# Zero-padding the bias rows of the convolutions and the gate to 128 partitions

### Which function is being tuned?

```python
def _conv1x1(x, w, b):
    return jnp.einsum('oc,bchw->bohw', w, x) + b[None, :, None, None]
...
fuse_Query = _conv1x1(FQ, Wq, bq).reshape(B, C, H * W)
...
fuse_Value = _conv1x1(fuse, Wv, bv)
return fuse_Value + fuse_Value * mask
...
logits = x @ gate_w + gate_b
probs = jax.nn.softmax(logits, axis=-1)
idx = jnp.argmax(probs, axis=-1)
...
x = x + _L0_conv_ref(_ln_c(x), ...)   # FQ is a high-pass filter of the normed image
t = _to_tokens(x)
t = t + _L0_ffn_ref(_ln_t(t), ...)    # one of 8 experts for each token, 256 -> 1024 -> 256
```

### What was edited?

The tiles of the convolutions' biases and of the ones against them, and the gate's two, now have 128 partitions. The host hands in arrays of 128 rows, of which the first two (the first one for the gate) hold the bias and the others zeros. The matmuls contract over all 128 rows. The ones are 1.0 in every row. The bias input grows from 4 KB to 256 KB, the gate's from 128 B to 16 KB. The bytes on each partition stay the same.

```diff
--- before.py
+++ after.py
@@ -123,11 +123,11 @@
         query_scope.close()
         gate1 = sb("gate1", [P, 2 * KC * C], F32, one)
         wv_hl = sb("wv_hl", [P, 2, KC, C], F32R, one)
-        biases = sb("biases", [2, 2, C], F32R, one)
-        ones2 = sb("ones2", [2, P], F32R, one)
+        biases = sb("biases", [P, 2, C], F32R, one)
+        ones2 = sb("ones2", [P, P], F32R, one)
         bias_scope = ExitStack()
-        bias_raw = sb("bias_raw", [2, 2, C], F32, bias_scope)
-        bias_hi = sb("bias_hi", [2, 2, C], F32R, bias_scope)
+        bias_raw = sb("bias_raw", [P, 2, C], F32, bias_scope)
+        bias_hi = sb("bias_hi", [P, 2, C], F32R, bias_scope)
         bias_scope.close()
         m8 = sb("m8", [P, E * NT], F32, one)
         pick = sb("pick", [P, CT, E], F32, one)
@@ -159,8 +159,8 @@
         eps = sb("eps", [P, 2], F32, one)
         std = [sb(f"std{b}", [P, CT], F32, one) for b in range(2)]
         qs = sb("qs", [P, 6, KC], F32, one)
-        gb_row = sb("gb_row", [1, CT * E], F32, one)
-        ones1 = sb("ones1", [2, P], F32, one)
+        gb_row = sb("gb_row", [P, CT * E], F32, one)
+        ones1 = sb("ones1", [P, P], F32, one)
         tri = sb("tri", [P, P], BF16, one)
         ones_b = sb("ones_b", [P, P], BF16, one)
         iota_e = sb("iota_e", [P, CT, E], F32, one)
@@ -1162,7 +1162,7 @@
                 if past(k, 1):
                     pe.wait_ge(routed, (k - 1) * ROUTED + 2)
                 uT = work_uc[2 + m % 2]
-                pe.matmul(banks[:, 6, 0:CT * E], ones1[0:1, :], gb_row[:, :], start=True, stop=False)
+                pe.matmul(banks[:, 6, 0:CT * E], ones1[:, :], gb_row[:, :], start=True, stop=False)
                 for j in range(CT):
                     for u in range(KC):
                         last = pe.matmul(banks[:, 6, j * E:(j + 1) * E], uT[:, u, j * P:(j + 1) * P], gate_col[:, u, :],
@@ -1321,6 +1321,14 @@
     return fwd, inv
 
 
+def on_rows(row, n):
+
+
+    out = np.zeros((P,) + row.shape[1:], row.dtype)
+    out[:n] = row
+    return out
+
+
 def kernel(**inputs):
     import concourse.bacc as _bacc
     from concourse.bass_utils import run_bass_kernel_spmd as _run
@@ -1331,8 +1339,8 @@
     arrays = {
         "x": a["x"].reshape(C, HW),
         "wT": np.concatenate([a[c + "Wq"].T, a[c + "Wv"].T], 1),
-        "b_qv": np.tile(np.stack([a[c + "bq"], a[c + "bv"]])[None], (2, 1, 1)),
-        "gate_w": a[f + "gate_w"], "gate_b": np.tile(a[f + "gate_b"], CT).reshape(1, CT * E),
+        "b_qv": on_rows(np.stack([a[c + "bq"], a[c + "bv"]])[None], 2),
+        "gate_w": a[f + "gate_w"], "gate_b": on_rows(np.tile(a[f + "gate_b"], CT)[None], 1),
         "w1": a[f + "w1"], "w2": a[f + "w2"],
         "b12T": np.concatenate([a[f + "b1"].reshape(E, KF, P).transpose(2, 0, 1).reshape(P, E * KF),
                                 a[f + "b2"].reshape(E, KC, P).transpose(2, 0, 1).reshape(P, E * KC)], 1),
```

### What does the profiler show before the change?

How to read it: one execution, slowest core, us unless ns; L and a number is a source line. 1 busy time by engine, 2 the same in 40 slices (tenths; PEclk the granted TensorE clock), 3 DMA queues, 4 the chain that set the end, 5 groups by cost and what they waited for, 6 DMA issues and landing times.

```text
span 1135.7 us, 16410 instructions
## 1 busy us (share of the span) xinstructions
PE 989.4 (87%) x5068; PEld 824.4 (73%) x5068; DVE 717.9 (63%) x1444; ACT 586.5 (52%) x962; POOL 359.6 (32%) x254
## 2 busy tenths in 40 slices
PE   4555779999999999699989989899899898999654
PEld 4554537777888888588878878788787787888544
DVE  6887934557666775346667566666676566765643
ACT  6885344543343344266645655566466465655323
POOL 1030044433457775413133223331333233322200
PEclk8776959999667686699999999999999999999866
DMA  5369970001111111521232032212320323100099
GB/s 153 114 197 232 270 248 14 17 7 38 35 44 58 50 43 44 151 53 40 67 73 81 3 90 74 72 40 70 73 81 26 90 73 86 41 5 18 1 314 352
DMA packets 58253, 100.59 MB, mean 89 GB/s; under 512 B 6266, under 2 KB 37038, under 8 KB 58062
## 3 DMA queue, kind: packets, MB, share of 16 engines
q1 hardware_dynamic: 38936, 50.91, 16.1%
q0 software_dynamic: 13664, 38.93, 12.1%
q10 hardware_dynamic: 5590, 10.02, 2.3%
HBM read 51.48 MB, written 53.47 MB: 92 GB/s over the span
## 4 chain that ended last, share of the span: by engine, by line
PE 76%; issue 7%; DVE 5%; ACT 5%; DMA 5%; ACTq 1%; POOL 0%; DVEq 0%; POOLq 0%; SPq 0%
PE banks L1212 22%; PE banks L1229 21%; PE banks L1127 13%; PE banks L1064 5%; PE banks L1129 4%; PE banks L1168 4%; DMA out_dram<-planar 3%; ACT work L517 3%; PE banks L1245 2%; PE banks L1119 2%; PE banks L1196 2%; DVE qT L774 1%; DVE work L766 1%; ACT planar L668 1%; DMA ut<-in_inv 1%
## 5 line engine op out<-in xcount | busy, mean ns | idle before, releaser
L1229 PE MATMUL banks<-h_hl,w_hl 128*128 128x480 f32 x1152 | 286.4, 385 | 20.6 <-DVE y L987 20.6
L1212 PE MATMUL banks<-x_hl,w_hl 128*128 128x480 f32 x1152 | 295.1, 392 | 0.1
L981 DVE TENSOR_TENSOR h_hl<-h,h_hl 128x480 fp32r<-128x480 f32 x192 | 154.0, 806 | 199.2 <-ACT h L612 196.9
L1229 PEld LDWEIGHTS banks<-h_hl,w_hl 128*128 128x128 f32 x1152 | 218.1, 190 | 58.3 <-DVE h_hl L981 22.9
L611 ACT ACTIVATE h_hl<-banks,b12s 128x480 fp32r<-128x480 f32 x192 | 127.0, 662 | 227.5 <-PE banks L1212 222.1
L1212 PEld LDWEIGHTS banks<-x_hl,w_hl 128*128 128x128 f32 x1152 | 215.9, 192 | 33.6 <-ACT h L612 0.5
L462 POOL DMA_INDIRECT token_y<-y_rows,number x96 | 106.2, 1106 | 377.1 <-DVE y_rows L1009 358.1
L612 ACT ACTIVATE h<-banks,b12s 128x480 f32<-128x480 f32 x192 | 125.5, 653 | 0.0
L445 POOL DMA_INDIRECT slot_rows<-ut,slot x72 | 86.3, 1198 | 68.0 <-DVE slot L942 51.5
L456 POOL TENSOR_TENSOR w_hl<-w_raw,w_hl 128x2048 fp32r<-128x2048 f32 x14 | 64.3, 4594 | 62.9 <-ACT w_hl L582 62.8
L1127 PE MATMUL banks<-wv_hl,hi 128*128 128x256 f32 x288 | 80.7, 376 | 0.0
(11 more groups left out here) (138 smaller groups left out, 1547.9 us busy)
## 6 DMA issues: line engine op xcount, KB each, us to landing
w_raw<-in_w SPq DMA_DIRECT2D x16, 1024.0 KB, 5.9
slot_rows<-ut POOLq DMA_DIRECT2D x8, 1590.0 KB, 36.6
rows<-slot_rows SPq DMA_DIRECT2D x24, 496.9 KB, 7.9
work<-in_x SPq DMA_DIRECT2D x18, 512.0 KB, 3.8
token_y<-ut POOLq DMA_DIRECT2D x6, 1536.0 KB, 17.3
y_in<-token_y SPq DMA_DIRECT2D x18, 512.0 KB, 11.8
out_dram<-planar ACTq DMA_DIRECT2D x18, 512.0 KB, 6.4
ut<-in_inv SPq DMA_DIRECT2D x18, 96.0 KB, 1.9
```

The source lines that it names most:

```text
L981: dve.tensor_tensor(part[:, 1, :], h32[f % 2][:, :], part[:, 0, :], ALU.subtract).then_inc(h_lo, 1)
L1212: last = pe.matmul(o, w1_hl[b][:, wp, u, f * P:(f + 1) * P], x_hl[m % 2][:, xp, u, :], start=n == 0, stop=n == 5)
L1229: last = pe.matmul(banks[:, 3 + u, 0:STEP], w2_hl[b][:, wp, f, u * P:(u + 1) * P], part[:, hp, :], start=f == 0 and wp + hp == 0, stop=f = ...
```

### How fast was the old version?

| what | value |
|---|---|
| median of 3 runs | 1137.53 us (1136.26 to 1148.65) |
| span of the profiled execution | 1135.7 us |
| PE busy over the span | 989.4 us (87%) |
| share of the critical chain: convolution matmuls L1127 / bias matmuls L1129 | 13% / 4% |
| bias matmuls L1129 (2x256), all | 144, 61.8 us, mean 429 ns |
| gate bias matmuls L1165 (1x32) | 18, written as 36 records |
| query stage, 200 to 220 us | PE 20.00 of 20.00 busy, DVE 10.19, ACT 10.44, POOL 8.97, granted clock 1.00 |
| DMA of the gate's bias | 459 ns |
| DVE, the bias split L735 on 2 partitions | 680 ns |

### What was predicted before the run?

TensorE was taken to set the pace in both stages. Gains of 27 (query), 32 (value) and 2 (gate) less 1 us (start) sum to 60 us, nearly all on the path: 1077 us, between 1056 and 1100.

### Faster or slower?

The edit saved 4.0% of the run time.

The kernel takes 1090.77 us (median of 4 runs, 1089.06 to 1094.44) against 1136.89 us before (4 runs). The ratio is 0.9602, with a 95% interval of 0.9561 to 0.9644: 46 us less. The profiled execution has a span of 1092.7 us, 43.0 us under the 1135.7 us of before.

The account below looks back on a forecast made before the run.

Parts of the forecast that it names:

- The main cause: Convolutions: TensorE drains around the 2-row matmul, its weight load not hidden; with 128 rows 0.84 us instead of 1.21.
- The query stage: 72 query convolutions at full clock, each 0.37 us shorter, give back 27 us.
- The value stage: 72 value convolutions, mostly at half clock, each about 0.45 us shorter as a mean over both clocks: 32 us.
- I let the two cancel: Value stage: a clock kept up longer by denser work against VectorE and GpSimd holding TensorE up; net zero.
- the full-clock front: Value convolution: 0.10 us lost in its first matmuls at full clock, included in the 0.48 us gain at half clock.
- The gate: The gate's 1-row matmul, made 128 rows, gives perhaps 2 us.
- The start and the rest: At the start, the bigger bias load and DVE operations on more partitions cost at most 1 us.
- The way to a slower kernel: Gaps independent of rows, or TensorE waiting and losing its query-stage clock, about 1150 us; slower by over 1%: 0.02.

### Why was the prediction right, and where one term of it was wrong?

The forecast was 1077 us (1056 to 1100); 1090.8 us was measured. It gave 60 us of gain, and 46 came.

**The main cause, right.** The prediction read two gaps around the 2-row bias matmul as TensorE draining before and after a matmul on fewer rows. They are what the change removed: the bias matmul now starts 0.12 us after its forerunner (0.20 before) and the next convolution 0.12 us after it (0.31 before), and a convolution takes 0.84 us instead of 1.21. With the bias matmuls over 64 rows the kernel took 1134.2 us, with its gaps as at 2 rows; over 65 rows it took 1089.3 us, without gaps. So the gain comes from staying above 64 rows, not from filling 128. That the weight load is not hidden in the gaps is seen: before, it began together with the bias matmul, after the change 0.11 us ahead of it. That the time between is a drain is inferred from the starts of the matmuls, and from the step between 64 and 65 rows.

**The query stage, right, with some luck in the size.** Expected were 72 x 0.37 = 27 us, measured 27.8 us (104.6 to 76.8 us). TensorE paced this stage before and still is busy for 75.4 of 76.9 us. But a part of the 27.8 us is not the gaps: in the first 20 us of the stage TensorE was granted 0.88 of its clock instead of 0.61. With the bias matmuls over 64 rows, all gaps in place and 0.91 granted there, the stage took 99.5 us, and against that the change brought 22.7 us. Why the clock differed there is open. VectorE's busy time rose from 53.5 to 66.2 us, since its casts now overlap GpSimd's additions (up to 2.08 us instead of 0.68 in steady state). That cost TensorE 1.5 us of waiting, near the end of the stage.

**The value stage, where the sum failed.** Expected were 32 us for the convolutions and 2 us for the gate, with "I let the two cancel" for a higher clock and for waits on other engines. The work on TensorE shrank by even more than that, by 38.3 us (busy 176.1 to 137.8 us, with the granted clock up from 0.73 to 0.80). At half clock a convolution gave back some 0.6 us (2.09 to 1.45 us in the pair that was read), more than the 0.48 us that the prediction took from the full-clock front and an upper bound of its steps. But TensorE's idle time rose from 2.5 to 22.1 us, which took 19.6 us back, and the stage became 18.7 us shorter. The mis-sized term is the waits. They did not cancel against the clock; they took half of the stage's gain. With 65 rows, in a kernel that runs as the changed one does, the idle time was 22.7 us and the stage 153.7 us at a clock of 0.84, so the idle time is well founded and the stage's time is not known to better than some 6 us.

**Why the waits were missed.** The prediction looked at the busy shares of VectorE and GpSimd, about two thirds, and saw room. It did not ask whether the two can work side by side. In the changed kernel GpSimd's subtraction (2.4 us per chunk, reads SBUF) holds up small VectorE operations with two SBUF inputs: the scan ahead of the count matmul lasted 2.68 us instead of 0.21 and TensorE waited 3.39 us for it. Such stretches were there before as well, where VectorE waited 49.9 us for TensorE in the stage and could absorb them. But there were fewer: VectorE was busy for 10 us more than in the kernel with the subtraction all but left out (122.9 against 112.5 us), in the changed kernel for 32 us more (144.3). The scan was not stretched in the trace of before; with the bias matmuls over 64 rows, gaps in place, it was three times, and TensorE waited for it for 1.2 us in the stage. So with the faster TensorE two things were different: the slack was gone (8.8 us left), and more operations met the subtraction. With the subtraction moved ahead of GpSimd's scatters of the token rows in its own queue, all work kept, the stretches on these small operations vanished and the kernel took 1078.2 us. With it all but left out it took 1058.6 us. In the kernel before, replacing it by fills left the value stage at 179.0 us, against 178.6. So the place of the subtraction is worth about 12 us in the changed kernel, close to the 14 us that were missing. How these 12 us come about is shown only in part. The move ended TensorE's wait for the scan (11.1 to 1.7 us) and its direct wait for the subtraction (6.1 to 0.7 us), but not its idle time: that was 25.1 us, now spent mostly on ScalarE's scaling ahead of the transposes (23.1 us). The stage became shorter because TensorE's busy time fell from 137.8 to 120.6 us, at a granted clock of 0.91 instead of 0.80. That the collision with the scan is the larger of the two parts is an inference from the changed kernel with fills in place of the subtraction: there the wait for the scan fell to 3.5 us while the direct wait grew to 10.2 us, and the kernel still took only 1080.1 us. What raised the clock is open.

**The gate, about right.** From the first count matmul to the first logit matmul it took 0.48 us before and 0.33 us after, so 18 x 0.15 = 2.7 us; 2 were expected.

**The start and the rest.** The bias split on VectorE began at 8.01 us instead of 6.26, as its larger load landed later, and its next statistics 0.75 us later than before: near the 1 us expected. The first query convolution came 1.7 us later, but over all kernels that were profiled this moment lies between 157.1 and 160.5 us without regard to the change, so it is not put down to it. The 1.9 us between value stage and expert layers are of one trace each and are left open.

**The way to a slower kernel** was that the gaps do not depend on the rows, or that TensorE loses its clock in the query stage. Neither came: the clock there was 0.97 against 0.92.

### What carries over to other kernels?

Between matmuls that use all 128 rows, a matmul over 2 or 64 rows cost some 0.37 us at full clock here (0.27 in its two gaps, 0.10 in the start of what follows) and, over 2 rows, some 0.6 us at half clock in the pair that was read; look at the starts around it, not at its own duration, and give its operands at least 65 rows, with zeros beyond the data. When an engine that paced a stage gets faster, the slack of the others is what it eats: check ahead which of their operations already run longer than their size explains, since those stretches can come onto the path, and expect them to fall differently in time. Here six such operations became fourteen, and the one that TensorE waits for, the scan, was not among the six in the trace of before. Then try where in its own queue the operation that stretches them can stand, before moving it to another engine.

### What did the runs show of the hardware that was not expected?

Which of VectorE's operations is held up depends on what both engines do. During the subtraction, which reads and writes SBUF, the scan, the shift and the one-hot comparison (two SBUF inputs each) were stretched from about 0.2 us to 2.7, 2.9 and 3.0 us. The count's product with the one-hot tile at L923 (inputs in PSUM and SBUF) and the reciprocal L695 (one SBUF input) began during it three times each and stayed at 0.19 and 0.17 us. During fills, which only write, the scan stayed at 0.21 us, though it began as close ahead of them (0.15 us) as of the subtraction (0.20 us), and the copy of 8 elements took 2.46 us. This copy never fell on the subtraction, so whether that holds it up is not shown; but in the query stage casts with one SBUF input beside GpSimd's addition, which reads and writes, took up to 2.08 us instead of 0.68 (ns min/median/max in the changed kernel):

```profile
L822 DVE CAST hi<-work x18: 682/1551/2078, 156.4 to 230.9; 128x1024 fp32r<-128x1024 f32 x18
```

The Trainium skill, "SBUF — State Buffer", section "Who interferes with whom", says that a VectorE instruction with two SBUF inputs contends with a GpSimd instruction that reads SBUF but not with one that only writes, and that copies and casts can enter a 2-port mode and then contend. By that rule, the traces agree for the scan and the shift, for the copy against the fills and for the casts against the addition.

In the changed kernel TensorE's clock fell after a wait. The windows around the wait of 3.39 us (columns as above, the clock is the third number from the end):

```profile
355.00:357.60 2.60, 2.50 (x22) 2.51 (x22) 2.60 (x9) 1.07 (x2) 1.97 (x2) 1.00 0.32 108
357.60:361.20 3.60, 0.24 (x3) 0.04 (x1) 3.58 (x9) 1.25 (x2) 3.35 (x2) 1.00 0.20 75
361.20:363.00 1.80, 1.77 (x15) 1.77 (x16) 1.70 (x10) 0.66 (x2) 0.00 (x0) 0.87 0.00 0
363.00:367.40 4.40, 4.40 (x21) 4.40 (x22) 4.40 (x12) 1.42 (x3) 3.59 (x3) 0.50 0.17 61
```

At full clock ahead of the wait, TensorE worked at 0.50 (1.2 GHz) in the 4.4 us from 363.0 us on. Between the two lay the wait and the gate's small matmuls (128x8). That the wait brought the clock down is not shown: in the kernel before, the clock fell to 0.50 during the same matmuls of the gate, while TensorE had worked without a pause:

```profile
326.30:329.20 2.90, 2.90 (x19) 2.86 (x18) 2.79 (x9) 2.90 (x5) 0.99 (x1) 0.67 0.00 0
329.20:331.20 2.00, 2.00 (x9) 1.55 (x8) 1.88 (x6) 0.06 (x1) 1.67 (x2) 0.50 0.40 136
```

With the subtraction moved, TensorE was idle for as long in all (25.1 us) but in other places, and was granted 0.91 over the stage instead of 0.80. What brings the clock down was not isolated.
